# Four attention blocks on one core: one set of eight PSUM banks, four row tiles of narrow scores, masks added by VectorE

### Which function is being tuned?

```
x = L0(x, ctx)              # softmax over 128 memory rows, gate, RMS norm ("fuse")
x = L1(x, ctx, key_mask)    # 16 heads of 64: where(key_mask, q k^T, min) -> softmax -> v -> Wo; then GELU MLP ("one")
x = L2(x, ctx, types, pos)  # 16 heads of 16, rotary, causal: where(tril, q k^T, min) ("self");
                            # 16 heads of 8 against ctx, no mask ("cross"); SiLU MLP of two experts ("mlp")
x = L3(x, ctx, key_mask)    # as L1 with other weights ("three")
```

### Which lines change?

The three PSUM pools become one of eight banks, and each step in the new ORDER names its bank or banks (after a slash); the order of the steps is a new one too. The narrow scores of a batch are one step of four row tiles into four banks. No mask goes through TensorE: VectorE adds the mask to the scores as it copies them from PSUM to probs, which frees the bank; the maximum and the exponentials then read probs, the exponentials in place. The unmasked block still reads PSUM. Besides, each of the ten expert bins has its own row buffer, loaded as soon as its team's rows are written; the experts' gate and up weights are loaded from ScalarE's queue; results are stored from SyncE's queue and no longer from GpSimd's.

```diff
-        products, scores, attended = psum_pool("products", 3), psum_pool("scores", 3), psum_pool("attended", 2)
+        psum = psum_pool("psum", 8)
+        products = scores = attended = psum
...
+        def units_at_once(block):
+
+            return UNITS if block in ("self", "cross") else 2
...
 # TensorE, scores
-                    pair = [(block, q, 2 * i + e) for e in range(2)]
+                    many = units_at_once(block)
+                    pair = [(block, q, many * i + e) for e in range(many)]
...
-                        if i == 0:
-                            pe.wait_ge(s_keep, 1)
-                        for e in range(2):
-                            rows = slice(64 * e, 64 * e + 64)
-                            mm(banks[e][:], first_bf[rows, :], keep[rows, q * P:(q + 1) * P].unsqueeze(1).to_broadcast([64, GROUP, P]),
-                               start=True, stop=False)
...
                                 last[e] = mm(banks[e][:, t * P:(t + 1) * P], queries[s][rows, n], keys[s][rows, n],
-                                             start=False, stop=(t == 3))
+                                             start=True, stop=True)
                     elif block == "self":
...
-                        for e in range(2):
-                            mm(banks[e][:], ident_bf[:], causal[:].unsqueeze(1).to_broadcast([P, GROUP, P]), start=True, stop=False)
+                        copied(("qkT", block, q, 0), ("qkT", block, q, 1))
                         for c in range(DC):
-                            for e in range(2):
-                                rows = slice(32 * (2 * i + e), 32 * (2 * i + e) + 32)
+                            for e in range(many):
+                                rows = slice(32 * e, 32 * e + 32)
...
-                                             keys[s][rows, c * 256:(c + 1) * 256], start=False, stop=(c == DC - 1))
+                                             keys[s][rows, c * 256:(c + 1) * 256], start=True, stop=True)
                     else:
...
-                        for c in range(2):
-                            for e in range(2):
-                                rows = slice(32 * (2 * i + e), 32 * (2 * i + e) + 32)
-                                last[e] = mm(banks[e][:, c * 256:(c + 1) * 256], queries[s][rows, 0:P],
-                                             keys[s][rows, c * 256:(c + 1) * 256], start=True, stop=True)
+                        for e in range(many):
+                            rows = slice(32 * e, 32 * e + 32)
+                            last[e] = mm(banks[e][:], queries[s][rows, 0:P], keys[s][rows, 0:512], start=True, stop=True)
...
 # ScalarE, soft
+                    if block in MASKED_BLOCKS:
+
+                        b, h, unit = block_no[block, q], GROUP * i, probs[n % RING]
+                        for j in range(GROUP):
+                            last = nc.scalar.activation(unit[:, j, :], unit[:, j, :], ACT.Exp, bias=minus_max[:, b, h + j:h + j + 1],
+                                                        accum_out=total[:, b, h + j:h + j + 1])
+                        last.then_inc(s_masked, 1)
+                        continue
...
 # VectorE, soft
+                    if block in MASKED_BLOCKS:
+                        before = turn_before(key)
+                        if before is not None:
+                            attended.wait_full(dve, before)
+                        unit = probs[unit_no[key] % RING]
+                        mask = causal[:] if block == "self" else keep[:, q * P:(q + 1) * P]
+                        scores.empty(nc.vector.tensor_tensor(unit[:], scores.bank(key)[:].rearrange("p (g n) -> p g n", g=GROUP),
+                                                             mask.unsqueeze(1).to_broadcast([P, GROUP, P]), ALU.add), key)
+                        scores.wait_emptied(dve, key)
+                        nc.vector.tensor_reduce(minus_max[:, b, h:h + g], unit[:], AX.X, ALU.max, negate=True).then_inc(s_max, 1)
+                        continue
```

More of the change, by code:

```diff
@@ L52 @@
 WIDE = ("one", "three")
+MASKED_BLOCKS = ("self", "one", "three")
 def slot(block, q):
@@ L62 @@
 ORDER = """
[L63 to L121, removed]
-gu.mlp:11 rows.mlp:30 turn.one:70v turn.one:73v nT.one_ff:60s gu.mlp:20 turn.one:72s ff1.one:61 values.one:70v
@@ L123 @@
-values.one:71v ff1.one:60 gu.mlp:21 ff2.one:60 xn.self:60 gu.mlp:22 wo.one:70 xn.one_ff:70 nT.self:60s gu.mlp:12
-qkv.self:60 nT.one_ff:70v down.mlp:20 qkT.self:60s ff1.one:71 qkT.self:61 ff1.one:70 scores.self:60 soft.self:60
-xn.mlp:30 soft.self:61 ff2.one:70 down.mlp:10 turn.self:61s xn.self:70 nT.mlp:30s scores.self:61 soft.self:62
-nT.self:70v gu.mlp:30 rows.mlp:40 qkv.self:70 gu.mlp:31 gu.mlp:32 qkT.self:71 soft.self:63 qkv.self:71 rows.mlp:50
-xn.mlp:40 turn.self:62v inv.self:60 qkT.self:70s down.mlp:30 xn.mlp:50 turn.self:60v scores.self:70 nT.mlp:50s
@@ L168 @@
-wo.three:60 xn.three_ff:60 ff2.three:50 nT.three_ff:60s ff1.three:71 ff1.three:60 ff1.three:61 ff2.three:70
-ff2.three:60
+mem:00/0 mem:10/1 mem:20/2 scores.fuse:00/3 soft.fuse:00 scores.fuse:20/4 scores.fuse:10/5 soft.fuse:20 kv.one:00s/6
+turn.fuse:00v/7 kv.one:11s/0 soft.fuse:10 values.fuse:00/1 kv.one:13s/2 kv.one:02s/3 mcT:00/4 turn.fuse:10s/7
+kv.one:12s/6 rope:00/0 values.fuse:10/5 gate:00/1 turn.fuse:20s/2 mcT:10/3 kv.one:22s/4 values.fuse:20/7 xn.fuse:00
+gate:10/0 mcT:20/6 xn.one:00 kv.one:10s/5 xn.fuse:10 kv.one:01s/1 gate:20/2 nT.one:00s/3 kv.one:20s/4 kv.one:03s/7
@@ new lines @@
+q.one:01s/0 q.one:00s/6 kv.one:21s/5 xn.one:10 plan:00/1 nT.one:10s/2 scores.one:00/34 soft.one:00 scores.one:01/70
+soft.one:03 xn.fuse:20 q.one:10s/6 kv.one:23s/5 q.one:11s/2 inv.one:00 soft.one:01 scores.one:10/13 inv.one:03
+xn.one:20 soft.one:02 scores.one:11/06 inv.one:01 nT.one:20v/4 turn.one:00s/5 soft.one:12 turn.one:03s/2 q.one:20s/7
+soft.one:11 inv.one:02 turn.one:01v/4 q.one:21s/0 soft.one:13 inv.one:12 turn.one:02v/5 inv.one:11 scores.one:20/32
+values.one:00s/4 inv.one:13 values.one:01s/7 soft.one:10 inv.one:10 turn.one:12s/6 turn.one:11v/5 turn.one:13s/0
@@ new lines @@
+wo.one:00/4 turn.one:10s/1 xn.one_ff:00 values.one:11s/7 values.one:10s/6 scores.one:21/50 soft.one:20 nT.one_ff:00v/1
+soft.one:22 soft.one:21 inv.one:22 wo.one:10/4 xn.one_ff:10 inv.one:21 ff1.one:00/7 ff1.one:01/6 turn.one:22v/3
+nT.one_ff:10s/1 soft.one:23 turn.one:21s/5 inv.one:20 ff2.one:00/2 ff1.one:11/4 ff1.one:10/7 xn.self:00 turn.one:20s/6
+inv.one:23 nT.self:00v/3 ff2.one:10/1 xn.self:10 qkv.self:00/0 turn.one:23v/5 qkv.self:01/2 nT.self:10s/4
+qkT.self:01/7 qkT.self:00s/6 values.one:20v/3 values.one:21v/1 scores.self:00/0524 soft.self:00 soft.self:03
@@ new lines @@
+soft.self:01 qkv.self:10/6 soft.self:02 wo.one:20/7 qkT.self:11/3 turn.self:03s/1 turn.self:00s/0 inv.self:00
+qkT.self:10s/4 xn.one_ff:20 turn.self:01v/5 qkv.self:11/6 rT.self:00v/2 nT.one_ff:20s/7 turn.self:02v/3
+scores.self:10/1045 soft.self:12 values.self:00/6 ff1.one:21/2 ff1.one:20/7 soft.self:11 soft.self:10 soft.self:13
+wo.self:00/3 xn.cross:00 ckv.cross:00/4 ff2.one:20/6 nT.cross:00s/0 turn.self:12s/1 turn.self:10s/2 inv.self:10
+turn.self:11v/5 cq.cross:00s/7 turn.self:13s/3 xn.self:20 rT.self:10v/4 scores.cross:00/0612 soft.cross:03
@@ new lines @@
+rT.self:20s/4 soft.fuse:30 soft.cross:12 soft.cross:13 kv.one:30v/1 values.self:20/2 turn.fuse:30v/4 soft.cross:11
+kv.one:32s/5 values.fuse:30/1 soft.cross:10 wo.self:20/3 mcT:30/2 ckv.cross:20/4 turn.cross:11s/6 turn.cross:12s/1
+turn.cross:13v/0 inv.cross:10 turn.cross:10s/5 xn.cross:20 gate:30/7 rT.cross:10s/2 kv.one:33s/3 nT.cross:20s/6
+values.cross:10/4 ckv.cross:21/1 cq.cross:20s/5 xn.fuse:30 wo.cross:10/0 xn.one:30 mem:40/7 scores.cross:20/2364
+scores.fuse:40/1 soft.cross:21 nT.one:30v/5 soft.fuse:40 soft.cross:23 kv.one:41v/0 q.one:30s/7 soft.cross:20
@@ new lines @@
+turn.fuse:40v/5 kv.one:43v/3 turn.cross:21s/1 values.fuse:40/0 turn.cross:23s/5 soft.cross:22 scores.one:30/47
+mcT:40/3 soft.one:31 soft.one:30 q.one:31v/2 inv.cross:20 gate:40/0 turn.cross:22s/1 turn.cross:20s/5 rT.cross:20v/7
+inv.one:31 scores.one:31/63 values.cross:20/4 xn.fuse:40 kv.one:42s/2 wo.cross:20/0 mem:50/1 xn.one:40 inv.one:30
+kv.one:40s/5 nT.one:40v/7 kv.one:31s/4 soft.one:33 soft.one:32 scores.fuse:50/2 q.one:40v/0 q.one:41v/1 inv.one:32
+turn.one:30v/5 inv.one:33 turn.one:31s/7 soft.fuse:50 scores.one:40/34 scores.one:41/60 turn.one:32s/1 soft.one:41
@@ new lines @@
+turn.one:33v/5 values.one:30s/7 values.one:31s/2 turn.fuse:50s/4 soft.one:40 kv.one:50s/1 inv.one:41 soft.one:43
+soft.one:42 values.fuse:50/5 inv.one:43 inv.one:42 wo.one:30/3 inv.one:40 xn.one_ff:30 mcT:50/7 kv.one:52v/2 gate:50/4
+turn.one:42v/0 nT.one_ff:30s/6 turn.one:43v/1 turn.one:41s/5 turn.one:40v/7 ff1.one:31/3 ff1.one:30/4 values.one:41s/2
+xn.fuse:50 values.one:40s/6 xn.one:50 nT.one:50s/5 ff2.one:30/0 q.one:50v/1 q.one:51s/7 xn.self:30 scores.one:50/34
```

(135 more changed lines are left out.)

121 lines of the change are left out of this document (53 added, 68 removed).

### Where does the old version spend its time?

One profiled execution on the slowest core, in us unless ns is written; L12 is line 12 of the kernel. 1 busy time (PEld: TensorE's weight loads), 2 busy tenths in 40 slices (PEclk: granted clock), 3 DMA queues, 4 the chain that ended last, 5 costly groups with the idle time before them and its releaser, 6 DMA issues.

```text
span 704.9 us, 14470 instructions
## 1 busy us (share of the span) xinstructions
PE 683.2 (97%) x5452; PEld 572.3 (81%) x5452; DVE 383.0 (54%) x1000; ACT 396.2 (56%) x1411; POOL 130.4 (18%) x176
## 2 busy tenths in 40 slices
PE   8999999999999999999699998999999999999996
PEld 5788868678897867779598876878989988998886
DVE  1685566786655457776353445765454353634420
ACT  4465547676665485777363445565756545444741
POOL 3132200011332100011220000023222212323310
PEclk9999999999999999999899999999999999999999
DMA  8950000000000000001432741521330100000000
GB/s 296 411 211 1 1 1 8 9 24 24 10 2 0 1 2 15 25 9 23 144 119 96 290 163 51 211 85 36 122 111 16 61 16 23 2 15 18 1 1 23
DMA packets 15429, 47.19 MB, mean 67 GB/s; under 512 B 2049, under 2 KB 10241, under 8 KB 12801
## 3 DMA queue, kind: packets, MB, share of 16 engines
q1 hardware_dynamic: 13056, 42.23, 16.6%
q0 software_dynamic: 1152, 3.15, 1.3%
q10 hardware_dynamic: 1152, 0.88, 0.4%
HBM read 41.54 MB, written 4.72 MB: 66 GB/s over the span
## 4 chain that ended last, share of the span: by engine, by line
PE 82%; DMA 7%; DVE 5%; issue 2%; ACT 1%; SPq 1%; POOL 1%; DVEq 0%; POOLq 0%
PE products L949 18%; PE products L886 14%; PE attended L784 7%; PE products L960 6%; PE products L899 6%; PE attended L807 4%; PE scores L749 3%; PE products L969 3%; PE products L861 3%; DMA bin_x<-rows_in 2%; PE products L864 2%; PE scores L767 2%; PE scores L759 2%; PE products L874 2%; PE attended L815 2%
## 5 line engine op out<-in xcount | busy, mean ns | idle before, releaser
L1016 ACT ACTIVATE probs<-scores,minus_max 128x128 f32<-128x128 f32 x520 | 183.6, 377 | 97.2 <-DVE minus_max L1160 96.4
L1016 ACT ACTIVATION_READ_ACCUMULATOR probs<-scores,minus_max 128x1 f32 x520 | 111.8, 215 | 0.0
L1160 DVE TENSOR_REDUCE minus_max<-scores 128x4 f32<-128x512 f32 (+1 forms) x136 | 87.3, 658 | 44.2 <-PE scores L749 15.9
L659 POOL TENSOR_TENSOR rstd<-var_eps,minus_half 128x1 f32<-128x1 f32 x66 | 37.1, 562 | 381.5 <-DVE var_eps L1082 381.5
L666 POOL TENSOR_TENSOR probs<-probs,inv_total 128x512 f32<-128x512 f32 x64 | 66.6, 1043 | 111.0 <-DVE inv_total L1167 110.3
L784 PE MATMUL attended<-table,probs 128*128 128x128 f32 x520 | 75.9, 275 | 0.6 <-POOL probs L666 0.6
L784 PEld LDWEIGHTS attended<-table,probs 128*128 128x128 f32 x520 | 60.7, 141 | 13.8 <-issue 10.6
L886 PE MATMUL products<-xnT,w_q 128*128 128x128 f32 x512 | 64.4, 281 | 6.6 <-DVE xnT L478 6.2
L886 PEld LDWEIGHTS products<-xnT,w_q 128*128 128x128 f32 x512 | 61.5, 196 | 10.0 <-issue 9.4
L475 ACT ACTIVATE probsT<-attended 128x512 f32<-128x512 f32 (+1 forms) x79 | 45.5, 597 | 32.0 <-PE attended L784 31.6
L886 PE MATMUL products<-xnT,w_ff 128*128 128x128 f32 x512 | 61.4, 276 | 0.1
...
## 6 DMA issues: line engine op xcount, KB each, us to landing
...
```

What stands on the lines that cost most here:

```text
L659: nc.gpsimd.tensor_tensor(rstd[:, n:n + 1], var_eps[:, n:n + 1], minus_half[:], ALU.pow).then_inc(s_rstd, 1)
L1016: last = nc.scalar.activation(probs[n % RING][:, j, :], scores.bank(key)[:, j * P:(j + 1) * P], ACT.Exp, bias=minus_max[:, b, h + j:h + j ...
L1160: nc.vector.tensor_reduce(minus_max[:, b, h:h + g], scores.bank(key)[:, 0:g * P].rearrange("p (h k) -> p h k", h=g), AX.X, ALU.max, negate ...
```

### How fast was the old version?

| | |
|---|---|
| median of 3 runs | 706.47 us |
| the profiled execution | 706.64 us |
| its span | 704.9 us |
| TensorE (PE) busy | 683.2 us, 97% |
| weight loads (PEld) busy | 572.3 us, 81% |
| VectorE (DVE) busy | 383.0 us, 54% |
| ScalarE (ACT) busy | 396.2 us, 56% |
| GpSimd (POOL) busy | 130.4 us, 18% |
| granted TensorE clock | 0.991 of full speed |
| chain that ended last | PE 82%, DMA 7%, DVE 5% |

### Faster or slower?

New time over old: 0.9336, so faster.

The kernel after the change took 659.46 us against 706.69 us: a ratio of 0.9336 with a 95% interval of 0.9296 to 0.9375, or 47.2 us less. One of its four runs, which took 821.4 us at a granted clock of 0.754, is left out of the comparison. The profiled execution took 659.39 us, its span is 657.6 us.

What follows compares the result with a forecast made beforehand. The prediction took TensorE as the bound: 704.9 us, less 40 (22.0 for masks, 18 for row tiles), plus 2 for new waits, with measured time 1.6 us above the span, gave about 668 us, range 651 to 688.

Steps and rivals of the forecast that it cites:

- TensorE's time is the end: Whole kernel: TensorE is busy 683.15 of 705 us, so time taken off it comes off the end unless replacement work delays it.
- Four row tiles overlap as well as two, 18 us: Narrow scores of the two 16-head blocks: each falls from 64 passes to 32 passes' worth, saving 9 us in each.
- The masks give 22 us: Mask products on TensorE: key-mask products cost 12.5 us and causal ones 9.5 us; both go, saving 22.0 us.
- VectorE's 96 additions are hidden: VectorE's mask additions over 128x512: about 66 us more busy time, not a bound on average, though TensorE will wait sometimes.
- VectorE's busy time, reckoned at 449 us: VectorE over the whole kernel: busy time goes from 383 to about 449 us in some 665, not a bound on average.
- TensorE's 22 us of idle time stay: TensorE over the whole kernel: the 22 us that it is idle before the change stay about as they are.
- 2 us set aside for new waits: TensorE in attention: 2 us added because each unit's score-to-transpose chain grows by about 0.7 us and TensorE may wait.

### Why was the prediction right, and where its sum was not?

The main cause: TensorE bounds the kernel, and the change took work off it. With the narrow scores put back to two row tiles at a time the kernel took 676.1 us, 16.7 us more than the 659.5 us after the change (16 tiny products that the run needs to keep the halves apart are up to 2.8 us of it); with the masks put back on TensorE it took 670.7 us, 11.2 us more. The second cause is the row loads that the change brings besides: the kernel before with these alone took 691.9 us instead of 706.2, 14.3 us less. Put back to late loads in the kernel after, they cost 6.4 us. What they are worth hangs on the order of the steps: the kernel after with tiles, masks and row loads all undone took 697.1 us, 9.2 us less than the kernel before, and part of that is that the new order waits less for the late rows (TensorE's idle time between 300 and 440 us fell from 9.2 to 4.2 us). So 16.7 + 11.2 are 27.9 of the 47.2 us, and the other 19.3 us belong to the row loads, the order, the common banks and the store together: 14.3 us for the rows and about 5 for the rest by the run in the old order, 6.4 and about 13 by the run in the new one.

- **TensorE's time is the end: right.** It was busy for 97% of the span before and 98% after, and most of the work put back on it came back in the time (19.2 us of busy time as 16.7 us for the tiles, 12.9 as 11.3 for the mask products alone).
- **Four row tiles overlap as well as two, 18 us: right, 14 to 17 us by the run that undid it.** The two groups of narrow scores fell from 18.1 us each to 9.2 and 9.1, and in one step 16 instructions of 256 columns take 1.15 us where eight took 1.13. The Trainium skill, "TensorE: Matmul & The Clock Gate", section "Part 3: Packing small matmuls — row/col tiling", gives 3.07 times for four tiles of 32 rows and 512 columns; this case shows only four against two, and that is 1.98 (18.1 / 9.15) in busy time.
- **The masks give 22 us: mis-sized, they give 11.** The step that failed is taking the groups' busy time (12.5 and 9.5 us) as the time that ends with them. Put back, the mask products showed 20.5 us in their groups, raised TensorE's total by 12.9 us and the kernel's time by 11.2. Records of neighbours overlap: a pair of 0.39 us delayed its successor's start by 0.22. The Trainium skill, "Perfetto Trace Analysis", section "Identifying the Most-Contended Engine", says that matmul busy share is not a good measure of how close a kernel is to the roofline, because pipelined instructions look smaller in the trace. The runs here show another thing: the groups that went looked larger than their price, 20.5 us for 11.2.
- **VectorE's 96 additions are hidden: right as far as the runs show.** With the mask products on TensorE the kernel took 670.8 us with the additions and 670.7 without. Against them stands the bank that is freed sooner; each of the two may be worth a few microseconds that cancel. VectorE's busy time, reckoned at 449 us, was 418.8: the additions took the 65.5 us that were reckoned, but the new order gives 43 copies to ScalarE, and no run shows whether the additions would be hidden without that.
- **TensorE's 22 us of idle time stay: wrong, 8.5 of them went, and a lower clock with them.** The busy times that the prediction went by hold no single wait, and the largest were passed over as small. But one of 6.2 us and one of 2.8 us stood behind row loads that took 7.0 and 5.6 us behind weight loads, and the 16 products after the first gap took 3.58 us instead of 1.95, most of it at a granted clock of 0.50. The row buffers stood in the change and were given no term, nor was the new order.

So the time came out 9 us below the 668 us forecast: 12 us too many were counted for masks and tiles, against 19 us not counted for the rows, the order and the banks, and 2 us set aside for new waits that do not show. That it came so near is luck in part, for the two errors offset each other: with the masks at their measured price the sum would have given about 679 us, 20 us too many.
